# Output products of the last slot reordered around the state sums, unread products before the first transposes, silu table loaded early

**Profile.** The page is one execution under the profiler, slowest core; times in us unless marked ns, Lnnn a source line. Parts: engine busy times, 40 slices in busy tenths (PEclk is TensorE's granted clock), DMA queues, the critical chain, the costliest instruction groups (busy, mean ns, idle before and its releaser), DMA issues.

```text
span 1362.3 us, 16727 instructions; the slowest of 8 cores (1356.8 to 1362.3 us)
## 1 busy us (share of the span) xinstructions
PE 1159.2 (85%) x4352; PEld 454.8 (33%) x4352; DVE 1329.3 (98%) x821; ACT 1190.7 (87%) x1899; POOL 72.0 (5%) x101
## 2 busy tenths in 40 slices
PE   5687886899888888799997898898888999878987
PEld 2232332333333333233333343333333333333432
DVE  6899999999999999999999999999999999999996
ACT  3899989989899898998989989899988988799781
POOL 1010100000000000000000000000000000110100
PEclk9886776878778898777778887788977888898877
DMA  9666855455654465444583555554554346454421
GB/s 278 100 110 98 126 99 141 108 109 89 117 117 72 109 124 98 104 111 86 117 127 72 102 116 126 80 108 92 106 101 90 54 78 139 82 147 85 93 50 63
DMA packets 94508, 143.97 MB, mean 106 GB/s; under 512 B 31232, under 2 KB 55360, under 8 KB 94416
## 3 DMA queue, kind: packets, MB, share of 16 engines
q1 hardware_dynamic: 80736, 117.99, 35.4%
q0 software_dynamic: 13680, 24.91, 17.4%
HBM read 101.45 MB, written 35.65 MB: 101 GB/s over the span
## 4 chain that ended last, share of the span: by engine, by line
PE 28%; DVE 28%; issue 21%; ACT 18%; DMA 4%; DVEq 1%; ACTq 0%; SPq 0%
DVE h L734 24%; ACT da L894 10%; PE pS L500 7%; PE pB L467 4%; DMA u<-u 3%; PE pC L477 3%; PE pX L435 2%; PE pO L435 2%; PE pR L487 2%; PE pO L514 2%; PE pO L511 2%; PE pX L511 2%; DVE y L750 1%; PE pX L514 1%; ACT L894 1%
## 5 line engine op out<-in xcount | busy, mean ns | idle before, releaser
L734 DVE TENSOR_TENSOR_SCAN h<-da,u 128x2056 f16<-128x2056 f16 x256 | 1119.5, 4424 | 3.4 <-ACT da L877 1.8
L894 ACT ACTIVATE da<-dl,consb 128x512 f16<-128x512 f16 x1024 | 651.7, 711 | 1.7 <-DVE dl L753 1.0
L500 PE MATMUL pS<-h,eye 128*128 128x512 f16 x1024 | 316.5, 442 | 160.3 <-DVE h L734 160.1
L500 PEld LDWEIGHTS pS<-h,eye 128*128 128x128 f16 x1024 | 102.2, 107 | 340.5 <-issue 316.0
L467 PE MATMUL pB<-xin,wx 128*128 128x512 f16 x512 | 167.9, 488 | 2.8 <-DMA wx<-w_x 2.2
L477 PE MATMUL pC<-xin,wx 128*128 128x512 f16 x512 | 140.8, 425 | 0.0
L487 PE MATMUL pR<-xnT,win 128*128 128x512 f16 x512 | 137.0, 417 | 0.0
L365 POOL DMA_DIRECT2D yt<-ost x56 | 47.8, 854 | 1049.1 <-ACT ost L955 1017.2
L467 PEld LDWEIGHTS pB<-xin,wx 128*128 128x128 f16 x512 | 54.3, 116 | 96.1 <-issue 87.2
L477 PEld LDWEIGHTS pC<-xin,wx 128*128 128x128 f16 x512 | 55.6, 109 | 79.1 <-issue 63.3
L894 ACT ACT_TABLE_LOAD x63 | 80.8, 1283 | 1.1
(11 more groups left out here) (140 smaller groups left out, 917.6 us busy)
## 6 DMA issues: line engine op xcount, KB each, us to landing
wo<-wos SPq DMA_DIRECT2D x56, 512.0 KB, 6.5
xt<-x SPq DMA_DIRECT2D x48, 512.0 KB, 5.9
u<-u SPq DMA_DIRECT2D x62, 384.0 KB, 3.2
yt<-xt SPq DMA_DIRECT2D x60, 256.0 KB, 7.8
yt<-ost POOLq DMA_DIRECT2D x56, 256.0 KB, 5.6
wx<-w_x POOLq DMA_DIRECT2D x15, 256.0 KB, 8.9
xnT<-x SPq DMA_DIRECT2D x4, 512.0 KB, 7.1
da<-w_in SPq DMA_DIRECT2D x4, 512.0 KB, 11.3
```

Of the source, the lines that this page charges most:

```text
L500: mm = te.matmul(pS[s % 2][:, :], eye[:, :], h[:, n * SEG + 2:(n + 1) * SEG], start=(n == 0), stop=(n == NST - 1))
L734: v.tensor_tensor_scan(h[:, g * GW:(g + 1) * GW], da[:, g * GW:(g + 1) * GW], u[p][:, :], 0.0, op0=ALU.mult, op1=ALU.add).then_inc(v_scan, 1)
L894: sc.activation(da[:, n * SEG + 2:(n + 1) * SEG], dl[s % 2][:, :], AF.Exp, scale=cc(C_AL + k * NST + n)).then_inc(act_da, 1)
```

**Timings so far.**

- time, median of 3 runs: 1364.24 us (1362.29 to 1365.52)
- profiled execution, its time and its span: 1363.85 us, 1362.3 us (cores 1356.8 to 1362.3)
- VectorE (DVE) busy: 1329.3 us, 98%
- ScalarE (ACT) busy: 1190.7 us, 87%
- TensorE (PE) busy: 1159.2 us, 85%
- four scans of a slot, mean of one: 4424 ns
- one table load on ScalarE, mean: 1283 ns
- mean granted TensorE clock, die 0 and die 1: 0.842, 0.818

**Reference program.**

```python
def ref(x):                                   # x: (16, 2048, 1024), f32
    xn = layernorm(x)
    x_and_res = xn @ in_proj_w.T + in_proj_b
    x_in, res = silu(x_and_res[..., :1024]), x_and_res[..., 1024:]
    ssm = x_in @ x_proj_w.T + x_proj_b        # dlt_raw (16), B (1024), C (1024)
    delta = clip(softplus(dlt_raw @ dt_proj_w.T + dt_proj_b), 1e-5, 0.1)
    A = clip(-exp(A_log), -5, -0.01)          # (1024, 16 states)
    # over time: h = clip(h * exp(A*dt) + B*dt*x_in); y = sum_n(h) * C + D*x_in
    attn = (y * silu(res)) @ out_proj_w.T + out_proj_b
    ffn = real/imaginary product of xn with a tensor-train matrix (512 x 512 each)
    return x + attn + ffn
```

**Patch.**

`last_mm(3)` goes, with seven of its eight k blocks, ahead of the sums of scan 1; `last_mm(4)` and `last_mm(5)` (seven blocks each) stand between the sums of scans 1 and 2; `last_mm(6)` and the seventh block of outputs 0 to 2 between those of scans 2 and 3. The number of output products is the same. `keep_busy(n)` multiplies the identity by itself n times into a PSUM bank whose content nobody reads; 24 such products run once the statistics of the first two tiles are there, 8 behind the first transpose and 8 behind the last. ScalarE does one silu on a single column, into a buffer that is written again later, ahead of the silu evictions of the first chunk.

```diff
+            def keep_busy(n):
+
+                for _ in range(n):
+                    te.matmul(pDT[:, 0:128], eye[:, :], eye[:, :], start=True, stop=True)
+
             te.wait_ge(v_eye, 1)
-            for t in range(NTT):
+            te.wait_ge(v_mv, 2)
+            keep_busy(24)
+            transpose(0, 0)
+            keep_busy(8)
+            for t in range(1, NTT):
                 transpose(0, t)
+            keep_busy(8)
             for m in range(DCH):
                 x_in(0, m)
...
                 for (c, i) in wf_at[s]:
                     wf_mm(i)
+                if s == NSL - 1:
+                    last_mm(3, 0, 7)
                 if 0 <= s < NSL:
                     sums(s, 1)
...
                 if s == NSL - 1:
-                    for m in range(3, 7):
-                        last_mm(m, 0, 6)
+                    last_mm(4, 0, 7)
+                    last_mm(5, 0, 7)
                 if 0 <= s < NSL:
                     sums(s, 2)
                 if s == NSL - 1:
-                    for m in range(7):
+                    last_mm(6, 0, 7)
+                    for m in range(3):
                         last_mm(m, 6, 7)
...
             for t in range(2):
                 evac_xT(0, t)
+            sc.activation(msq[:, 0:1], eps_c[:, :], AF.Silu)
 
             def silu_x(c, m):
```

**Estimate beforehand.** The prediction took VectorE (98% busy) to bound the kernel, so only its idle time at the front and behind the last scan could go. Tail 2.5 plus front 1.2 made 3.7 us: 1360.5 us, range 1357.0 to 1363.5.

**After the run.** Run time stayed within half a per cent, down by 0.15%.

| | before | after |
|---|---|---|
| time, median of 22 runs | 1363.86 us (1362.0 to 1365.73) | 1361.62 us (1359.88 to 1365.5) |
| ratio, 95% interval | | 0.9985 (0.9978 to 0.9991), 2.0 us (1.2 to 3.0) |
| profiled execution, span and cores | 1362.3 us (1356.8 to 1362.3) | 1360.7 us (1356.6 to 1360.7) |
| VectorE busy | 1329.3 us | 1329.0 us |
| TensorE busy | 1159.2 us | 1153.0 us |

The change is faster, by less than forecast: 0.15% (0.09 to 0.22). The forecast had given "faster by over 0.2%" a chance of 0.65 and "within 0.2%" 0.29; the measured ratio lies in the second. VectorE does the same work; the last three rows, read from the timelines of all eight cores in one execution of each kernel, say where its idle time went: out of the tail, and hardly out of the front.

What follows compares the result with a forecast made beforehand.

Steps and rivals of the forecast that it cites:

- Tail: Behind the last scan: seven output products moved into TensorE's idle time start the last sums earlier, 2.5 us off.
- Front: Before the first scan: Ln and delta eviction start 2.0 us earlier, less 0.8 for a possible half clock: 1.2 us off.
- The middle: Between front and tail, bound by VectorE: it passes on the front's gain of 1.2 us.
- The other way: Tail at 1.2 GHz: last sums start about 3 us later, front gives its gain back, 1367.2 us; slower had 0.06.

**Why the prediction was right in direction and range, and too large.**

The measured outcome, 2.0 to 2.2 us, comes from the tail. Behind the last scan VectorE waited 3.66 us before and 1.39 us after (means of eight cores), 2.3 us less, while the distance from the last statistics of the second chunk to the first scan stayed at 10.0 us (10.25 before) and the stretch from the start of the first scan to the end of the last at 1297.7 us (1297.5 before). Timed alone, the reordered last slot was 1.6 us faster (0.4 to 3.0) and the changed front 0.8 us (2.0 faster to 0.4 slower). The times by themselves would allow the front a share; that it is small is read from the traces, one execution of each kernel. The main cause stands on more of them: with the old order of the last slot VectorE waited 2.57 to 4.42 us on 16 cores in two executions, with the new order 1.34 to 1.53 us on all 32 cores in four.

The time, 1361.62 us, lies in the range of 1357.0 to 1363.5, and the gain is a little over half of the 3.7 us forecast, 0.15% where the greatest chance (0.65) was given to over 0.2%. The tail was right by its mechanism. The front brought almost nothing: of its 1.2 us, 0.25 came in the distance from the statistics to the first scan, less than the 1.15 us by which two executions of the unchanged front differ. The tail's 2.5 us alone would have forecast 1361.7 us: that the time lies in the range owes nothing to the front.

- **Tail, forecast 2.5 us: right.** The forecast put seven output products into TensorE's idle time before the second group of sums and counted 32 products left behind it; the last sums would start 2.1 us earlier, or 3.0 where they meet the end of the scan. They met it: they start 0.14 or 0.15 us behind the scan on every core. On the core of the forecast the wait fell by 2.9 us (4.42 to 1.53). The mean gain is smaller, 2.3 us, because the old wait depends on TensorE's clock: 4.42 us on the cores of the die with the lower clock, 2.6 to 3.1 on the others. The pace of 0.296 us a product, on which the forecast counted, was itself a mean of 0.38 us right behind the idle time and 0.26 later; at 0.26 throughout, 39 products take 10.2 us instead of 11.5. So on that core the reordering won twice, by fewer products and by the low clock that no longer followed the idle time. It doesn't need the second: with the reordered last slot alone, the seven products behind 2.28 us of idle time took 3.17 us on one core, and its wait was 1.35 us too. In an execution with a better clock (0.87 to 0.89 on the eight cores instead of 0.81 to 0.85), with the old last slot, the mean wait was 2.97 us, so there was less to win.
- **Front, forecast 2.0 us less 0.8: this step failed.** That the eight input products would end about 3.4 us sooner was right: the delta product behind them started at 38.31 us before and 34.95 after, means of eight cores. Two terms behind it were wrong. First, the Ln (the logarithm with which ScalarE begins the normalisation of the second chunk) was to start 0.1 to 0.2 us behind the statistics. I had taken only the silu table load off the path; the exp/ln table load of 1.28 us comes directly before the Ln, behind the wait for the statistics, and so ends 1.37 us behind them however early silu is done. So on the core of the forecast the Ln came 0.7 us closer to them (2.11 to 1.37 us), not 2.0. Loading that table before the wait moved the Ln to 0.09 or 0.10 us behind the statistics on seven of eight cores. Second, the idle time that the early input products leave on TensorE was put at a little over 2 us, with half a chance of a low clock afterwards. It was 3.87 us on core 5 (1.03 to 4.95 on the eight), and the product behind it on the way to the first scan, the first B product, took 2.85 to 3.59 us on seven of eight cores and 2.27 on the eighth: a mean of 3.17 us against 1.90, 1.3 us lost. The Ln came 1.4 us closer to the statistics (2.77 to 1.38 us, means), and the product behind it took 1.3 us more. With 24 unread products put into that idle time, the B product took 1.90 to 2.28 us and the kernel was 3.3 us faster than before instead of 2.0.
- **The unchanged front is a poor base line.** That the first input product takes 3.57 us was read from one core of one execution. In another execution of the same front it took 1.89 us on three cores and 3.57 on five, and the first scan then came 9.10 us behind the statistics on average, not 10.25. Part of the front's gain was on offer only in some executions.
- **The middle passes the gain on: right, as far as the times resolve it.** With unread products in the idle time and the exp/ln table loaded before the wait, the first scan came 2.3 us closer to the statistics than in the whole change and the kernel was 2.0 us faster than it, by ratios of 0.9970 (0.9959 to 0.9981) and 0.9985 (0.9978 to 0.9991) to the kernel before.
- **The other way**, the tail at 1.2 GHz and 3 us slower, did not come: on core 5, whose granted clock was 0.81 on the whole, the seven products took 2.01 us, 0.26 each from start to start, and fitted.

The table load bears on the first miss: before the change too it stood directly before the Ln. By the Trainium skill, "ScalarE: Activation LUTs", in the section on table sets, a compiler pass puts a load before every activation that needs one; the trace agrees, since the load at 36.40 us follows the end of the statistics at 36.32 and not the last silu, which had ended at 33.21.

**What to carry to other kernels.**

Work taken off an engine ahead of a fixed event turns into idle time in front of that event: follow the chain past it, ask which fixed costs stand behind the wait (a table load does, unless something before the wait asks for that table), and what the idle time does to TensorE's clock. In a last stage, put just as many independent products between two dependent groups as the producer's next step covers, and none behind the last one. Before an effect of 1 or 2 us is read from a start-up stretch, look at that stretch on all cores.

**What the runs showed of the hardware.**

Equal idle stretches did not have equal consequences. In the kernel with the unread products and the early silu alone, TensorE was idle for 3.66 us on core 6 and the product behind took 3.59 us; on core 4 of the same run it was idle for 3.47 us and the same product (the first B product) kept its 1.90:

```profile
39.32 0.37 PE L455 MATMUL pDT<-dlt,wdt 16*128 16x512 f16 x1 [3.47 <-ACT dlt L879]
39.62 1.90 PE L467 MATMUL pB<-xin,wx 128*128 128x512 f16 x8
```

Of the 16 first B products of this run and of the whole change, two kept full speed; with the idle time filled by 24 more unread products, 15 of 16 took 1.90 to 2.28 us. By the Trainium skill, "TensorE: Matmul & The Clock Gate", in the part on the clock gate, the default is 1.2 GHz and activity releases it; the trace agrees on core 5, with granted clocks of 1.00 before the change (1.02 us idle) and 0.50 after it (3.87 us idle) in the stretch from 40 to 46.5 us. What decided between cores 4 and 6 above, no run shows.

The granted clock also sat at 0.81 for long stretches, with products 2.10 us apart instead of 1.73. Core 0 of the kernel after (stretch, its length, busy time of PE, PEld, DVE, ACT and POOL, granted clock, DMA share, GB/s):

```profile
36.00:40.00 4.00, 2.54 (x10) 0.72 (x8) 1.69 (x6) 2.90 (x5) 0.00 (x0) 0.81 1.03 180
40.00:46.50 6.50, 5.44 (x24) 2.20 (x25) 4.34 (x7) 4.79 (x10) 0.00 (x0) 0.81 0.99 119
```

In the kernel before this core stood at 1.00 in both stretches. By the Trainium skill, "TensorE: Matmul & The Clock Gate", in the part on the clock gate, there is a peak-current limit of 13/16 of the clock for the whole die when three or more of its cores run dense products. The share agrees with the 0.81; the whole die does not: with the unread products and the early silu alone, cores 0 and 1 stood at 0.81 from 28 to 46.5 us while cores 2 and 3 of the same die stood at 0.99 to 1.00 until 40 us, and core 2 until 46.5.

The unread products may bring it on sooner. From 28 to 36 us none of 16 cores with the unchanged front (two executions) stood at 0.81, and 12 of 32 with the changed front did (four executions: 4 cores in the whole change, 2 without its tail, 6 with the idle time filled, none with the exp/ln table early too). No run separates this from chance or from the early end of the input products. At 0.81 the first B product took 2.27 us instead of 1.90, so this too takes a little of the front's gain back.
